# Where the up weights of a slot come from in the shared-expert stages: a copy in SBUF or a fetch from DRAM

### What does this kernel compute?

```python
def _L2_ffn_ref(x, shared_w1, shared_w2, experts_w1, experts_w2, gate_w):
    x_flat = x.reshape(T, D)                       # T = 4096, D = 128, HIDDEN = 512
    shared = jnp.einsum('td,dh->th', x_flat, shared_w1.T)
    shared = jnp.einsum('th,hd->td', jax.nn.silu(shared), shared_w2.T)
    gate_logits = x_flat @ gate_w.T
    top_k_gates, top_k_idx = jax.lax.top_k(gate_logits, TOP_K)     # 2 of 8
    top_k_gates = jax.nn.softmax(top_k_gates, axis=1)
    gates = ... .at[jnp.arange(T)[:, None], top_k_idx].set(top_k_gates)
    h = jnp.einsum('td,ehd->teh', x_flat, experts_w1)
    expert_out = jnp.einsum('teh,edh->ted', jax.nn.silu(h), experts_w2)
    selected = jnp.einsum('ted,te->td', expert_out, gates)
    return (shared + selected).reshape(B, S, D)
...
x = x + 0.5 * _L2_ffn_ref(_layernorm(x, axis=-1), ...)
x = x + _L2_attn_ref(_layernorm(x, axis=-1), ...)
x = x + 0.5 * _L2_ffn_ref(_layernorm(x, axis=-1), ...)
```

### What was edited?

In the shared stages `w_up` is no longer kept in SBUF. SyncE loads the offset of each slot to a register and starts a load of 128 x 512 numbers (256 KB) from DRAM to one of eight buffers, as soon as the product that read the buffer last is done; each buffer has its own semaphore. VectorE's `choose_w` is left out there. The 18 units of the slot loop go to every fourth slot instead of every third, and `add` runs at later slots. The gated stages stay as they are.

```diff
--- before.py
+++ after.py
@@ -299,11 +299,11 @@
     halves = 2 if gated else 1
     T, E = TILES, EXPERTS
     W = E * HID
-    w_up = st.sb("w_up", [P, halves * W])
+    w_up = st.sb("w_up", [P, halves * W]) if gated else None
     xn = lines[:, 0:T * P].rearrange("p (t n) -> p t n", n=P)
     both = lines[:, 0:4 * TOPK * CW].rearrange("p (c r k n) -> p c r k n", c=4, r=TOPK, k=CT)
     R, YB = (8, 8) if gated else (24, 8)
-    HT = 4
+    HT, WB = 4, 2 if gated else 8
     fetched = [gathers_behind(s) for s in range(-1, SLOTS)]
     xr = room[:, 0:R * P].rearrange("p (r n) -> p r n", n=P) if gated else st.sb("xr", [P, R, P])[:]
     hT, silu = (room[:, at:at + n * CW].rearrange("p (u n) -> p u n", u=n) for at, n in ((1024, HT), (3072, 2)))
@@ -351,7 +351,7 @@
     dest = st.sb("dest_index", [P, SLOTS], U32)
     woff = st.sb("woff", [P, SLOTS], U32)
     xrT = st.sb("xrT", [P, 2, P])
-    chosen = st.sb("chosen_w", [P, 2, halves, HID])
+    chosen = st.sb("chosen_w", [P, WB, halves, HID])
     h_all = st.sb("h_all", [P, 2, CW]) if shared else None
     bank = [st.ps(f"bank{i}") for i in range(8)]
     ps_g, ps_p, ps_t, ps_l = bank[0], bank[3], bank[4:6], bank[6]
@@ -368,6 +368,7 @@
     s_blank, s_average, s_centred, s_across, s_aside_copied, s_shift = (
         st.sem(n) for n in ("blank", "average", "centred", "across", "across_copied", "shift"))
     s_sup, s_sh, s_sdn, s_sadd = (st.sem(n) for n in ("sh_up", "sh_h", "sh_down", "sh_added"))
+    s_fetched = [st.sem(f"w_fetched{i}") for i in range(8 if shared else 0)]
     s_xt, s_xc, s_wc, s_gate, s_up, s_silu, s_h, s_down, s_y = (
         st.sem(n) for n in ("x_turned", "x_copied", "w_chosen", "gate", "up", "silu", "h", "down", "y"))
     s_yl = [st.sem(f"y_loaded{i}") for i in range(4)]
@@ -386,9 +387,9 @@
     ROWS, DEST, WOFF, WEIGHTS = PLACED + 4, PLACED + 7, PLACED + 10, PLACED + 15
     UNITS = 4 * CHUNKS if shared else 0
     CHOOSING, PLACING, ASIDE, BEHIND = (2, 3, 1, 2) if shared else (0, 0, 0, 0)
-    AT, EVERY = 4, 3
+    AT, EVERY = 4, 4
     TURNED_AT = (1, 2, 5, 6)
-    ADDED = {7: 3, 19: 4, 31: 5, 43: 6, 52: 7}
+    ADDED = {9: 3, 25: 4, 41: 5, 57: 6, 69: 7}
     BEFORE = CHOOSING + PLACING + ASIDE * (GROUPS_T * TOPK - 1) + BEHIND
 
     def group(i):
@@ -397,7 +398,7 @@
     with st.block() as block:
         @block.sync
         def _(sp):
-            for f in range(halves):
+            for f in range(halves if gated else 0):
                 cols = slice(f * W, (f + 1) * W)
                 sp.dma_start(w_up[:, cols], up_all[:, cols]).then_inc(s_wl, 16)
             for i in range(GROUPS_T):
@@ -406,6 +407,13 @@
                 sp.dma_start(to, group(i)).then_inc(s_stored, 16)
             if prefetch:
                 prefetch(sp)
+            if shared:
+                sp.wait_ge(s_chain, WOFF)
+                for s in range(SLOTS):
+                    e = sp.value_load(woff[0:1, s:s + 1], min_val=0, max_val=7 * HID)
+                    if s >= WB:
+                        sp.wait_ge(s_up, s - WB + 1)
+                    sp.dma_start(chosen[:, s % WB, 0], up_all[:, 0:W][:, bass.ds(e, HID)]).then_inc(s_fetched[s % WB], 16)
             for i in range(YB):
                 sp.wait_ge(s_sc[i], outs0[i] + 16 * len(range(i, SLOTS, YB)))
             sp.wait_ge(s_stored, 16 * GROUPS_T)
@@ -577,12 +585,15 @@
 
             def up(s):
                 pe.wait_ge(s_xc, s + 1)
-                pe.wait_ge(s_wc, s + 1)
+                if gated:
+                    pe.wait_ge(s_wc, s + 1)
+                else:
+                    pe.wait_ge(s_fetched[s % WB], 16 * (s // WB + 1))
                 if s >= 2:
                     pe.wait_ge(s_h, s - 1)
                 for half, out in ((0, A), (1, B))[:halves]:
                     for j in range(4):
-                        mm = pe.matmul(out[s % 2][:, j * P:(j + 1) * P], chosen[:, s % 2, half, j * P:(j + 1) * P],
+                        mm = pe.matmul(out[s % 2][:, j * P:(j + 1) * P], chosen[:, s % WB, half, j * P:(j + 1) * P],
                                        xrT[:, s % 2, :], start=True, stop=True)
                     mm.then_inc(s_up if half == halves - 1 else s_gate, 1)
 
@@ -596,7 +607,8 @@
                 mm.then_inc(s_down, 1)
 
             pe.wait_ge(s_chain, WOFF)
-            pe.wait_ge(s_wl, 16 * halves)
+            if gated:
+                pe.wait_ge(s_wl, 16 * halves)
             turn_x(0)
             place(0)
             for s in range(SLOTS + 2):
@@ -815,7 +827,7 @@
             if shared:
                 add(2)
 
-            w_by_half = w_up[:].rearrange("p (f n) -> p f n", f=halves)
+            w_by_half = w_up and w_up[:].rearrange("p (f n) -> p f n", f=halves)
 
             def choose_w(s):
                 e = v.value_load(woff[0:1, s:s + 1], min_val=0, max_val=7 * HID)
@@ -837,12 +849,14 @@
                 v.tensor_tensor(hT[:, s % HT, :], silu[:, s % 2, :], B[s % 2][:], ALU.mult).then_inc(s_h, 1)
 
             v.wait_ge(s_chain, WOFF)
-            v.wait_ge(s_wl, 16 * halves)
-            choose_w(0)
+            if gated:
+                v.wait_ge(s_wl, 16 * halves)
+                choose_w(0)
             copy_x(0)
             for s in range(SLOTS):
                 if s + 1 < SLOTS:
-                    choose_w(s + 1)
+                    if gated:
+                        choose_w(s + 1)
                     copy_x(s + 1)
                 if gated:
                     multiply(s)
```

### What did one profiled run look like?

The page is one execution under the profiler, slowest core; times in us unless marked ns, Lnnn a source line. Parts: engine busy times, 40 slices in busy tenths (PEclk is TensorE's granted clock), DMA queues, the critical chain, the costliest instruction groups (busy, mean ns, idle before and its releaser), DMA issues. The chain is left out here.

```text
span 3654.9 us, 62960 instructions
## 1 busy us (share of the span) xinstructions
PE 3049.2 (83%) x21353; PEld 1968.3 (54%) x21353; DVE 2409.3 (66%) x6525; ACT 2037.7 (56%) x3059; POOL 1150.4 (31%) x1213
## 2 busy tenths in 40 slices
PE   4679999786659957999999688688678876998899
PEld 3533333344548842222222388567656774887687
DVE  7778887675864468999997654552285225666564
ACT  4459999664522236999999422333344324663564
POOL 4432220212556631100100466466536660001000
PEclk9879999897969987999999799899989998999899
DMA  1042210000021132000000311311202113000100
GB/s 57 1 128 64 67 51 13 1 1 24 1 76 42 42 97 70 29 20 24 25 20 2 121 41 42 103 51 44 68 18 67 44 44 110 1 1 1 66 9 12
DMA packets 80309, 155.00 MB, mean 42 GB/s; under 512 B 21873, under 2 KB 40113, under 8 KB 77697
## 3 DMA queue, kind: packets, MB, share of 16 engines
q1 hardware_dynamic: 59184, 105.08, 8.7%
q0 software_dynamic: 20816, 45.91, 4.3%
HBM read 102.09 MB, written 48.23 MB: 41 GB/s over the span
## 5 line engine op out<-in xcount | busy, mean ns | idle before, releaser
L2590 ACT ACTIVATE core_pr<-core_two 128x1024 f32<-128x1024 f32 (+3 forms) x896 | 787.7, 935 | 48.1 <-PE core_two L2557 44.3
L2626 DVE TENSOR_REDUCE core_mx<-core_one 128x1 f32<-128x512 f32 x778 | 491.6, 684 | 21.0 <-PE core_one L2509 13.6
L2569 PE MATMUL core_ps_o<-core_pr,core_vals 128*32 128x512 f32 (+3 forms) x3584 | 434.0, 559 | 1.7 <-ACT core_oT L2601 1.5
L2509 PE MATMUL core_one<-arena,queries 64*128 64x512 bf16 (+3 forms) x1472 | 375.5, 365 | 26.7 <-PEq L62 18.0
L2557 PE MATMUL core_two<-queries,arena 64*128 64x512 bf16 (+3 forms) x1792 | 342.0, 360 | 9.3 <-ACT core_pr L2590 6.8
L2509 PEld LDWEIGHTS core_one<-arena,queries 64*128 64x128 bf16 x1472 | 113.6, 95 | 293.4 <-DVE core_mx L2626 132.2
L585 PE MATMUL moe_first_bank<-moe_first_xrT,moe_first_chosen_w 128*128 128x128 f32 x1704 | 225.5, 283 | 52.3 <-DVE moe_first_xrT L830 46.2
L585 PE MATMUL moe_second_bank<-moe_second_xrT,moe_second_chosen_w 128*128 128x128 f32 x1704 | 223.7, 282 | 54.0 <-DVE moe_second_xrT L830 48.8
L2443 POOL COPY core_vals<-arena 128x288 f32<-128x288 f32 x32 | 14.7, 459 | 783.5 <-PE core_ps_o L2569 783.5
L585 PEld LDWEIGHTS moe_first_bank<-moe_first_xrT,moe_first_chosen_w 128*128 128x128 f32 x1704 | 206.9, 196 | 68.0 <-DVE moe_first_xrT L830 59.6
L585 PEld LDWEIGHTS moe_second_bank<-moe_second_xrT,moe_second_chosen_w 128*128 128x128 f32 x1704 | 205.4, 195 | 68.8 <-DVE moe_second_xrT L830 61.9
(11 more groups left out here) (637 smaller groups left out, 7172.1 us busy)
## 6 DMA issues: line engine op xcount, KB each, us to landing
arena<-expert_out SPq DMA_DIRECT2D x64, 256.0 KB, 3.7
expert_rows<-arena SPq DMA_DIRECT2D x13, 512.0 KB, 3.0
q_parts<-qkv_parts SPq DMA_DIRECT2D x16, 384.0 KB, 2.6
k_parts<-qkv_parts SPq DMA_DIRECT2D x16, 384.0 KB, 3.4
queries<-q_parts SPq DMA_DIRECT2D x64, 96.0 KB
arena<-k_parts SPq DMA_DIRECT2D x64, 96.0 KB
moe_first_w_up<-in_m_up SPq DMA_DIRECT2D x3, 2048.0 KB, 8.4
moe_second_w_up<-in_m_up SPq DMA_DIRECT2D x3, 2048.0 KB, 8.6
```

The costliest lines, as they stand in the source:

```text
L2509: pe.matmul(one[bank[e]][:, 0:width], q_sb[rows, hq, pair, qt * P:(qt + 1) * P], k_sb[rows, hq, pair, kc * CW:kc * CW + width], start=True ...
L2569: mm = pe.matmul(ps_o[h * 32:(h + 1) * 32, off:CW], vals[:, hq % 2, j, h, :], pr[:, (n * N2 + k) % KEPT, h // 2, h % 2, off:CW], start=(j ...
L2590: a.activation(pr[:, step % KEPT, i, :, off:CW], two[spot[e] % 2][:, :, off:CW], ACT.Exp, scale=HD ** -0.5).then_inc(s_wide, 1)
L2626: v.tensor_reduce(at, scores, AX.X, ALU.max).then_inc(s_read, 1)
```

### How fast was the old version?

| | |
|---|---|
| time, median of three runs | 3650.79 us |
| the profiled execution's own time | 3656.77 us |
| its span in the profile | 3654.9 us |
| TensorE matmuls busy | 3049.2 us, 83% |
| VectorE busy | 2409.3 us, 66% |
| ScalarE busy | 2037.7 us, 56% |
| GpSimd busy | 1150.4 us, 31% |
| mean granted TensorE clock | 0.930 |
| read from and written to DRAM | 102.09 MB and 48.23 MB |

### Did it help?

The kernel needs nearly the same time, 0.32% more.

The changed kernel takes 3664.29 us, the median of 11 runs (3655.34 to 3671.61), beside 3650.79 us for 11 runs of the kernel before. The ratio is 1.0032 with a 95% interval of 1.0019 to 1.0044, that is 11.7 us more (6.9 to 16.1). The forecast was 3648 us and practically no change.

What follows compares the result with a forecast made beforehand. It took the ring transpose, copy, product to bound the shared slot loops, with no engine filling a slot. Minus 0 to 14 us for the copy, plus 3 for the later start, gave 3648 us, range 3605 to 3680.

Steps and rivals of the forecast that it cites:

- Spreading the 18 remaining shared units over 69 slots rather than 52 leaves the same work.: Shared-expert units in the slot loops of both shared stages: moving them leaves the same work; no term in the sum.
- the only way to slower that it named: Both shared slot loops: 256 KB more a slot delay gathers and scatters by 0.3 us, 43 us in all, so 3690 us.
- VectorE's copy was hidden: Shared slot loops: the weight copy mostly runs while VectorE would wait; removal gives 0 to 0.1 us a slot.
- The rival that TensorE's 27.3 us of idle time in the first loop's row came from that copy: Shared slot loops: TensorE's idle time before up products is tied to VectorE's weight copy; 59 us over both stages, 3592 us.
- The later first product: Start of each shared slot loop: the first up product comes about 1.5 us later, some 3 us over two stages.

### Why was the prediction wrong?

**What the measured outcome comes from.** In the slot loop of a shared stage, 18 units of the shared expert's work are laid between the slots. Moving them from every third slot to every fourth makes the kernel slower: alone, with the weights still resident, it cost 13.6 us (9.2 to 18.4), against 11.7 us (6.9 to 16.1) for the whole change. Fetching the weights from DRAM instead of copying them, with the units left in place, cost 5.5 us (2.2 to 9.2), and leaving VectorE's copies out brought nothing. The parts add to 19 us, and as a difference the spreading adds only 6.2 us to the kernel that fetches. The intervals are wide enough for the sum and the whole to agree, and the chips differ, so an overlap of the two costs is neither shown nor excluded.

**The step that failed: "Spreading the 18 remaining shared units over 69 slots rather than 52 leaves the same work."** The work is the same and the time is not. The forecast put no term for it in the sum, and named no rival on it. Its range of 3605 to 3680 us holds the measured 3664.29 us by its width: the only way to slower that it named was traffic, to which the runs below give no measurable part.
- The last slots are different slots. GpSimd issues gathers eight slots ahead, so the last ones fall early in the last nine slots: in the first loop of the kernel before the last gather starts at 2622.91 us and the last up product at 2630.60. The last up products there follow each other 2.00 and 1.89 us apart, with no idle time of TensorE between them. In the changed kernel the slot with the last unit took 4.71 us. With only two of the 18 units moved, to slots 64 and 68, the kernel was 4.4 us slower (0.4 to 8.8), and the last nine slots of the traced loops took 29.7 and 26.3 us, against 22.4 and 23.4 in the trace of the kernel that only leaves the copies out; part of the 29.7 us passed at half the clock. Not all of a late unit's work is paid: two of them need 4.6 us of TensorE, and the whole change lengthened this stretch by 3.5 and 2.5 us.
- The spacing seems to matter too. With units on every fourth slot up to slot 60 and none at the end, the kernel was 6.3 us slower (1.8 to 10.7), and the traced loops lost 3.3 and 3.0 us in the middle; a part of the 6.3 us belongs to that run's four units in the first seven slots, 2.1 and 2.0 us in the traces. The spreading as the change has it leaves one unit fewer in the middle than before, and the middle was still longer. Why four is worse than three is not settled; the last section has a rhythm of three slots that may bear on it. The clock goes with it: the mean granted clock was 0.9275 in this run against 0.9301 before, and 0.9312 with two late units and a spacing of three. Over the 174 runs of the changed kernel, of eight variants and of the kernel before beside them, each taken against its own kernel's mean, 0.001 less mean clock went with 1.8 us more (correlation -0.70). By that slope the clock would make 6.9 of the 13.6 us. But both quantities scatter, and the same runs fitted the other way, clock on time, give 3.6 us for 0.001, by which it would make all of it. Products of no use, put in to keep TensorE busy, halved the clock's deficit and cost 11 us net, so they did not show it to be the cause.
- Another possible cause was not tested. GpSimd's gather and scatter, with the 0.30 us before each, take 2.56 us a slot when it waits for nothing, as between these two gathers of the kernel before, with a scatter between them:

```profile
2604.65 0.97 POOL L457 DMA_INDIRECT moe_first_xr<-expert_rows,moe_first_row_index  x1 [0.30 <-issue]
2605.92 0.99 POOL L461 DMA_INDIRECT expert_out<-arena,moe_first_dest_index  x1 [0.30 <-issue]
2607.21 0.97 POOL L457 DMA_INDIRECT moe_first_xr<-expert_rows,moe_first_row_index  x1 [0.30 <-issue]
```

TensorE needs 3.65 us for a slot with a unit and 1.89 us without, 2.48 us in the mean of three slots with one unit. By these rows a run of slots without units may be held up by GpSimd's pace and not by TensorE's; no run changed GpSimd's work.

The Trainium skill's "TensorE: Matmul & The Clock Gate", in "HAM oscillation — how this bites in real kernels", says that recurring idle gaps in a loop let the clock fall to 1.2 GHz, and that the penalty is half of the throttled time. The traces agree on the fall. By that rule 0.001 of a 3690 us span would cost 3.7 us; the runs, with their 1.8 and 3.6 us by the two ways of fitting, do not decide on it.

**VectorE's copy was hidden: right.** The forecast gave its removal 0 to 14 us and expected little, since VectorE would wait anyway. With the copies left out and nothing put in their place the kernel took 0.4 us less (4.4 less to 4.0 more). The rival that TensorE's 27.3 us of idle time in the first loop's row came from that copy, worth 59 us, fell with it.

**The later first product: right in kind, too large.** The forecast took 1.5 us a stage from the 3.7 us of another 256 KB load, 0.2 us for the offsets' write, 0.45 us for a register load, and the issue, to which it gave no number and which must be some 0.7 us of its sum. The traced first product came 0.5 and 0.24 us later. From the end of the offsets' write to the first fetch's issue it was 1.04 us in the first stage, near the forecast's 1.2; the term that was too large is the load, 2.86 us from issue to use.

**Traffic: rightly kept out of the sum, but the fetches were not free.** The forecast's way to slower was that 256 KB a slot delay gathers and scatters by 0.3 us, a figure for which it had no row, for 43 us in all. With an eighth of the bytes the fetches cost 4.8 us (1.1 to 8.5) against 5.5 with all of them, so traffic has no part that these runs can measure. What is left, about 4 us beyond the later start, is not traced to a cause; per-slot register loads, issues and waits, or how they time the loop, are candidates. A run with eight fetches a stage, 3.7 us slower (1.1 less to 8.4 more), was too wide to tell.

### What carries over to other kernels?

Work that fills another loop's gaps has the price of the slots it lies in: before moving it, read the slots' pitch at the end of the loop as well as the mean, since slots that run at one engine's own pace have no gap to give. Removing work from an engine whose idle time is larger than that work, in the same ring of waits, buys nothing; the engine's wait grows by the same amount, here from 121.2 to 179.4 us. A change that bundles two edits should be priced edit by edit: the one that looked like a side note was at least as dear: 13.6 us alone, or 6.2 us as a difference, beside 5.5 us.

### What did the runs show that was not expected?

TensorE's results are taken up late in many slots. In the kernel before (timeline; the bracket is the idle time before the instruction) the transpose of a slot ends, by the model, at 2506.12 us, and nothing else stands between it and VectorE's copy, which starts at 2508.20; ScalarE, waiting for a down product whose end is put at 2505.1 us, starts at 2508.07:

```profile
2505.85 0.27 PE L571 MATMUL moe_first_bank<-ident,moe_first_xr 128*128 128x128 f32 x1
...
2508.07 0.28 ACT L693 ACTIVATE arena<-moe_first_bank 128x128 f32<-128x128 f32 x1 [2.40 <-PE moe_first_bank L594]
2508.20 0.29 DVE L830 COPY moe_first_xrT<-moe_first_bank 128x128 f32<-128x128 f32 x1 [3.34 <-DMA queries<-queries]
```

In other slots the copy starts 0.04 us after the transpose. Each copy set against the last transpose that ends before it, the mean lag over the 71 slots was 1.08 us in both loops of the kernel before, and 0.9 to 1.2 us in all variants, also without VectorE's copies. The lags are not spread evenly. In the kernel before they repeat every three slots, like the units: over slots 12 to 59 the mean was 0.04 us for the copy of every third slot, the ones with the units, and 1.7 and 1.9 us for the next two (1.6 and 1.9 in the second loop). With units on every fourth slot the pattern is broken: by place in the group of four the means were 1.5, 1.7, 0.6 and 1.1 us in the first loop of the spreading alone, and 2.3, 0.4, 0.6 and 0.7 us in the second. That may bear on why a spacing of four is worse than one of three; no run tested it. Lags of this kind may be part of what stands between TensorE's own pace (1.89 us without a unit) and the 3 us of a mean slot, where no engine's busy time fills a slot. No run took them away, and what they are stays open: the ends of matmuls are modelled, so TensorE may be busier than its rows say, as may also be read from the 11 us that useless products in its idle time cost.
